# Attention with a triangular solve: two PSUM places for units of maxima, one for scores and turned-back sums, and an inverse that carries the diagonal

## The diff under test

Three edits.

1. *PSUM places.* Jobs of maxima (units and turns) alternate between `pb[0]` and `pb[2]` (`unit_bank`), and PE waits for DVE's reading of the job two before. Scores and turned-back sums all take `pb[1]`, and PE waits for ACT's reading of the turn just before.
2. *One opening flag a bank.* In a unit of several row groups only the first multiplication in each bank carries `start`.
3. *The inverse of D - E instead of I - E/D.* POOL fills the diagonal of `zb` with `rdb` instead of ones, which makes that instruction wait for the turned reciprocals and stand right ahead of the scaling of `xb`. The right sides are left unscaled: POOL's multiplication of `rn` with `rdn` goes, and `next_rows` becomes two additions without a wait between them instead of two multiplications and an addition. The semaphore `rd_ready` goes; `rr_ready` now counts two a block of rows.

```diff
         def turn_bank(kind, which):
-            return pb[1 + turn_of[kind, which] % 2]
+            return pb[1]
+
+        def unit_bank(k):
+
+            return pb[2 * (k % 2)]
 
         def bank_free(eng, kind, which):
 
-            at = turn_of[kind, which] - 2
+            at = turn_of[kind, which] - 1
...
-                nc.gpsimd.memset(zb[:, ss % 2, :, :].rearrange("p k i -> p (k i)")[:, 0:NB * NB:NB + 1], 1.0).then_inc(s["zb_ready"], 1)
...
             def scaled(ss):
                 par = ss % 2
                 g.wait_ge(s["rdb_ready"], ss + 1)
+                nc.gpsimd.tensor_copy(zb[:, ss % 2, :, :].rearrange("p k i -> p (k i)")[:, 0:NB * NB:NB + 1], rdb[:, :]).then_inc(s["zb_ready"], 1)
...
-                lk(nc.gpsimd.tensor_tensor(to, to, rsb[:, par, :, :, 0:HD], ALU.add))
-                g.wait_ge(s["rd_ready"], ss + 1)
-                nc.gpsimd.tensor_tensor(to, to, rdn[:, par, :].rearrange("p (b h) -> p b h", b=2).unsqueeze(3).broadcast_to([P, 2, H, HD]), ALU.mult).then_inc(s["rn_ready"], 1)
+                nc.gpsimd.tensor_tensor(to, to, rsb[:, par, :, :, 0:HD], ALU.add).then_inc(s["rn_ready"], 1)
...
-                if k:
-                    if jobs[k - 1][0] == "unit":
-                        pe.wait_ge(s["max_red"], units_of[k])
+                if k >= 2:
+                    if jobs[k - 2][0] == "unit":
+                        pe.wait_ge(s["max_red"], units_of[k - 2] + 1)
                     else:
-                        pe.wait_ge(s["qm_ready"], turns_of[k])
+                        pe.wait_ge(s["qm_ready"], turns_of[k - 2] + 1)
+                to = unit_bank(k)
...
-                                  start=True, stop=not last_block, skip_group_check=True)
+                                  start=m == 0, stop=not last_block, skip_group_check=True)
...
-                    wait_alone(pe, "rr_ready", 3 * ss + c, "passed_pe")
+                    wait_alone(pe, "rr_ready", 2 * (3 * ss + c), "passed_pe")
...
             def begin_inverse(ss):
                 par = ss % 2
                 v.wait_ge(s["r_evac"], 2 * ss + 2)
-                if ss >= 2:
-                    v.wait_ge(s["rn_ready"], ss - 1)
                 if ss:
                     v.wait_ge(s["xb_ready"], ss)
+                    v.wait_ge(s["zb_ready"], ss)
...
                 for e in range(2):
-                    lk(V.tensor_tensor(parity(rr[rows, :, :, :], e), parity(pacc[tile_of(c, e), :, :, :], e),
-                                       rdn[rows, par, :].rearrange("p (b g e) -> p b g e", b=2, e=2)[:, :, :, e].unsqueeze(3).broadcast_to([NB, 2, G2, HD]), ALU.mult))
-                V.tensor_tensor(rr[rows, :, :, :], rr[rows, :, :, :], rn[rows, par, :, :, :], ALU.add).then_inc(s["rr_ready"], 1)
+                    V.tensor_tensor(parity(rr[rows, :, :, :], e), parity(pacc[tile_of(c, e), :, :, :], e), parity(rn[rows, par, :, :, :], e), ALU.add).then_inc(s["rr_ready"], 1)
```

More of the change, by code:

```diff
@@ L111, in adaln_block @@
             "r_done", "rT_sb", "rn_ps", "r_evac",
-            "rd_ready", "rdb_ready", "xb_ready", "zb_ready", "pool_link", "rn_ready", "z_ready", "px_done", "acur", "acc_done", "rr_ready",
+            "rdb_ready", "xb_ready", "zb_ready", "pool_link", "rn_ready", "z_ready", "px_done", "acur", "acc_done", "rr_ready",
             "xa_ld", "xr_ld", "tab_ld",
@@ L841, in max_job @@
                     for g2 in range(G2):
-                        last = mm(pb[0][:, g2 * P:(g2 + 1) * P], mx[:, g2, :], identb[:, :], start=True, stop=True)
+                        last = mm(to[:, g2 * P:(g2 + 1) * P], mx[:, g2, :], identb[:, :], start=True, stop=True)
                     last.then_inc(s["mT_done"], 1)
@@ L856, in max_job @@
                     for hh in range(2):
-                        place = pb[0][:, hh * 512 + m * w:hh * 512 + (m + 1) * w]
+                        place = to[:, hh * 512 + m * w:hh * 512 + (m + 1) * w]
                         last = mm(place, qa[64 * hh:64 * hh + KR, par, bb, g0 + m, :], kall[64 * hh:64 * hh + KR, batch(s_, bb), g0 + m, c0:c0 + w],
-                                  start=True, stop=not last_block, skip_group_check=True)
+                                  start=m == 0, stop=not last_block, skip_group_check=True)
                 if last_block:
@@ L862, in max_job @@
                         for hh in range(2):
-                            last = mm(pb[0][:, hh * 512 + (m + 1) * w - P:hh * 512 + (m + 1) * w], identb[:, :], maskb[:, :], start=False, stop=True, skip_group_check=True)
+                            last = mm(to[:, hh * 512 + (m + 1) * w - P:hh * 512 + (m + 1) * w], identb[:, :], maskb[:, :], start=False, stop=True, skip_group_check=True)
                 last.then_inc(s["max_lg"], 1)
@@ L1240, in max_job @@
                     v.wait_ge(s["mT_done"], turns_of[k] + 1)
-                    V.tensor_tensor(qm[:, par, bb, :, :].rearrange("p g n -> p (g n)"), qa[:, par, bb, :, :].rearrange("p g n -> p (g n)"), pb[0][:, :],
+                    V.tensor_tensor(qm[:, par, bb, :, :].rearrange("p g n -> p (g n)"), qa[:, par, bb, :, :].rearrange("p g n -> p (g n)"), unit_bank(k)[:, :],
                                     ALU.add).then_inc(s["qm_ready"], 1)
@@ L1247, in max_job @@
                 v.wait_ge(s["max_lg"], units_of[k] + 1)
-                V.reduce_max(mraw[:, bb, :, g0:g0 + count, c0 // 512], pb[0][:, :].rearrange("p (e n) -> p e n", e=2)[:, :, 0:count * w].rearrange("p e (m n) -> p e m n", n=w),
+                V.reduce_max(mraw[:, bb, :, g0:g0 + count, c0 // 512], unit_bank(k)[:, :].rearrange("p (e n) -> p e n", e=2)[:, :, 0:count * w].rearrange("p e (m n) -> p e m n", n=w),
                              AX.X).then_inc(s["max_red"], 1)
@@ L1272, in begin_inverse @@
                 v.wait_ge(s["r_evac"], 2 * ss + 2)
-                if ss >= 2:
-                    v.wait_ge(s["rn_ready"], ss - 1)
                 if ss:
                     v.wait_ge(s["xb_ready"], ss)
+                    v.wait_ge(s["zb_ready"], ss)
                 lk(V.reciprocal(rdn[:, par, :].rearrange("p (b h) -> p b h", b=2), rsb[:, par, :, :, HD]))
-                v.sem_inc(s["rd_ready"], 1)
                 lk(V.transpose(rdb[:, :], rdn[:, par, :]))
```

## The computation

```python
logits = einsum('bhqd,bhkd->bhqk', rotary(q), rotary(k)) * scale
probs = softmax(logits + causal_mask)
L = eye(s) - tril(probs, -1)                      # unit lower triangular
rhs = diagonal(probs)[..., None] * v
A = solve_triangular(L, rhs, lower=True)
x = x + ga * (A_heads_joined @ Wd.T + bd)
h = layernorm(x) * (1 + cb) + sb
x = x + gb * (silu(h @ Wg.T) * (h @ Wu.T) @ Wd2.T + picked_experts(h))
```

## The kernel as it stood

| | us |
|---|---|
| median of three runs | 2095.23 |
| profiled execution | 2099.86 |
| its span | 2098.1 |
| PE busy (share of the span) | 1551.9 (74%) |
| DVE busy | 1617.7 (77%) |
| ACT busy | 569.6 (27%) |
| POOL busy | 162.8 (8%) |

### Profiler output for the unedited kernel

The page is one execution under the profiler, slowest core; times in us unless marked ns, Lnnn a source line. Parts: engine busy times, 40 slices in busy tenths (PEclk is TensorE's granted clock), DMA queues, the critical chain, the costliest instruction groups (busy, mean ns, idle before and its releaser), DMA issues.

```text
span 2098.1 us, 49956 instructions
## 1 busy us (share of the span) xinstructions
PE 1551.9 (74%) x21856; PEld 1046.4 (50%) x21856; DVE 1617.7 (77%) x3771; ACT 569.6 (27%) x810; POOL 162.8 (8%) x137
## 2 busy tenths in 40 slices
PE   5763566766876777778787788478887888878786
PEld 4432454443544444445354456345565655647455
DVE  5972888888487686776767765578889889898897
ACT  2001122222332233333333336122313223131330
POOL 1001111110111011000101101000000000000000
PEclk9775555665555655655655666578988989889898
DMA  4578222220122020220202022200000000000000
GB/s 147 120 161 152 59 60 59 60 59 29 40 59 51 11 59 22 39 52 10 52 10 52 22 32 53 81 2 1 6 2 6 4 4 6 1 6 1 6 6 6
DMA packets 130498, 84.31 MB, mean 40 GB/s; under 512 B 100710, under 2 KB 118248, under 8 KB 125800
## 3 DMA queue, kind: packets, MB, share of 16 engines
q1 hardware_dynamic: 130280, 81.11, 16.9%
HBM read 31.54 MB, written 49.28 MB: 39 GB/s over the span
## 4 chain that ended last, share of the span: by engine, by line
DVE 35%; PE 28%; issue 19%; DMA 6%; SPq 6%; ACT 3%; POOL 3%; DVEq 0%; POOLq 0%
DVE mraw L1248 5%; DVE zb L1296 5%; DVE tb L1291 5%; PE pb L1012 4%; DMA ed_d<-ed 3%; DVE iv L1360 3%; PE pb L1026 3%; PE pb L1037 3%; PE pb L927 2%; DVE sv L1353 2%; DMA cst<-ed_d 2%; PE pb L937 2%; DVE r L1436 2%; DVE su L1447 2%; POOL cst L555 1%
## 5 line engine op out<-in xcount | busy, mean ns | idle before, releaser
L1248 DVE TENSOR_REDUCE mraw<-pb 128x2 f32<-128x1024 f32 (+3 forms) x304 | 354.2, 1165 | 127.4 <-PE pb L863 84.9
L858 PE MATMUL pb<-kall,qa 48*128 48x512 bf16 (+3 forms) x768 | 165.5, 470 | 207.9 <-DVE mraw L1248 174.3
L634 ACT ACTIVATE et<-pb 128x1024 f32<-128x1024 f32 x224 | 228.5, 1023 | 301.8 <-PE pb L874 300.5
L1291 DVE TENSOR_TENSOR tb<-cst,zb 128x31 f32<-128x31 f32 (+15 forms) x496 | 192.5, 388 | 67.5 <-POOL cst L555 55.1
L1296 DVE TENSOR_TENSOR zb<-zb,tb 128x31 f32<-128x31 f32 (+15 forms) x496 | 198.2, 400 | 13.4
L907 PE MATMUL pb<-et,a_all 128*9 128x128 f32 x3584 | 202.9, 365 | 1.8 <-ACT et L634 1.3
L1026 PE MATMUL pb<-r,hoty 128*128 128x64 bf16 x3072 | 131.0, 212 | 65.1 <-DVE r L1436 54.9
L858 PEld LDWEIGHTS pb<-kall,qa 48*128 48x128 bf16 x768 | 38.1, 110 | 270.6 <-DVE mraw L1248 226.3
L1026 PEld LDWEIGHTS pb<-r,hoty 128*128 128x128 bf16 x3072 | 124.6, 111 | 76.8 <-DVE r L1436 57.3
L874 PE MATMUL pb<-qm,kall 50*128 50x128 bf16 x2304 | 158.4, 280 | 0.7 <-ACT ed L634 0.7
L1012 PE MATMUL pb<-h2T,down_s 128*128 128x512 f32 x256 | 133.4, 675 | 34.2 <-ACT su L709 34.2
(11 more groups left out here) (191 smaller groups left out, 2304.5 us busy)
## 6 DMA issues: line engine op xcount, KB each, us to landing
ed_d<-ed SPq DMA_DIRECT2D x32, 1024.0 KB, 4.5
cst<-ed_d SPq DMA_DIRECT2D x128, 64.0 KB, 4.9
qs_d<-qkp SPq DMA_DIRECT2D x48, 128.0 KB, 2.4
ks_d<-qkp SPq DMA_DIRECT2D x48, 128.0 KB, 2.4
qa<-qs_d SPq DMA_DIRECT2D x64, 96.0 KB, 2.6
kall<-ks_d SPq DMA_DIRECT2D x8, 672.0 KB, 21.0
xin<-L_attn_hidden_states SPq DMA_DIRECT2D x4, 512.0 KB, 8.0
out<-xs SPq DMA_DIRECT2D x8, 256.0 KB, 2.2
```

The source lines that it names most:

```text
L634: nc.scalar.activation(dst, src, ACT.Exp, scale=SCALE).then_inc(s["exp_done"], 1)
L858: last = mm(place, qa[64 * hh:64 * hh + KR, par, bb, g0 + m, :], kall[64 * hh:64 * hh + KR, batch(s_, bb), g0 + m, c0:c0 + w], start=True, ...
L1248: V.reduce_max(mraw[:, bb, :, g0:g0 + count, c0 // 512], pb[0][:, :].rearrange("p (e n) -> p e n", e=2)[:, :, 0:count * w].rearrange("p e ...
L1291: V.tensor_tensor(tb[:, 0:u, 0:w], xb[:, par, j:j + 1, u:].broadcast_to([P, u, w]), zb[:, par, 0:u, j:j + 1].broadcast_to([P, u, w]), ALU. ...
```

## Forecast, written ahead of the run

PE and DVE were taken to wait for each other at a single buffer, PE setting the pace in solves, DVE outside. 41 + 13 + 10 + 13 - 3 - 6 = 68 us off 2099.86 gave 2032, 2027 on the median's scale; range 1968 to 2082.

## Measured

Run time went down by 3.6%.

The changed kernel takes 2020.57 us, the median of four runs (2016.23 to 2027.96), against 2096.46 us of the kernel before in the runs taken with it: a ratio of 0.964, 95% interval 0.962 to 0.966, 75 us less. Forecast was 2027. The profiled execution is one of 2016.23 us with a span of 2014.4, 83.7 us shorter than that of before; it is the fastest of the four, and that of before lies above its median, so their differences add up to a little more than the 75.

What follows compares the result with a forecast made beforehand.

Steps and rivals of the forecast that it cites:

- D: Early steps: the second place for units removes most fill waits and half those for the known part; 13 us, bounds 5-21.
- A: Outside the solve stretches: a second place for units removes 85% of DVE's 48.2 us fill waits; 41 us, bounds 24-48.
- B: Inside the nine solve stretches: the second place wins part of PE's 32.6 us idle time; 13 us, bounds 4-22.
- The rival of the clock: Attention: PE's clock rises above 0.50 in the solves, blocks taking 1.18 instead of 1.88 us; 1983 us, chance 0.05.
- C: Solves: right sides without scaling drop the third operation of `next_rows`, 0.420 us, 48 times; 10 us gained, bounds 5-20.
- E: Diagonal: the clear becomes a copy ahead of POOL's multiply, 0.2 us in 15 steps; 3 us lost, bounds 2-10.
- F: Attention: with one place, scores and turned-back sums wait for ACT's reading just before; 6 us lost, bounds 0-53.
- the slower rival: Attention: one place makes scores and exponentials a ring bound by ACT, 0.35 us a chunk; 2122 us, chance 0.08.
- The first step, nothing: First step: DVE's fill waits belong to a stretch ending in a wait for data from memory, so no gain.
- meet at the turns of maxima: Attention: PE and DVE run a fixed order and meet there 32 times; argued against winning all waits (1986 us, chance 0.17).
- neither engine is over 0.8 busy outside the solves: Outside solves: argument for the rival that everything that waits is won, 109 us in all; 1986 us, chance 0.17.

Runs made afterwards that it cites:

- the last run: Changed kernel with three places for last-step scores, plus the inverse's first operations one slot later so POOL's multiply runs beside reductions; 2005.01 us, ratio 0.9582.

## Looking back

### Why the prediction was right

The forecast was 2027, 68 us by the sum; measured were 75. The main mechanism held, the single place of units as what PE and DVE lost time at. The sizes of the terms were off in both directions, one term (D) failed, and one cause, the clock, was left out of the sum; that the total came so near is partly luck.

- *A and B, the second place in the later steps, 41 + 13 = 54 us.* The places alone gave 78 us in steps 6 to 14 of a fast execution, and 4.6 more were paid there for scores, so A and B are worth up to 83; by the medians it is nearer 73 (66, and the 13 of the scores, less some 5 of the first step and 1 of the early ones). A was DVE's fill waits outside the solves, 48.2 us, of which 41 were to go. 17.7 us of them are left, so 30 went. Yet the time there fell by 50, from 506 to 456 us (both edits): DVE's other idle time fell by 7, and its busy time outside by 12, some of its work having moved into the solves (busy 124.4 us there for 127.0, although the operations dropped from `next_rows` had made up some 11). So A's total is near, but not by the waits that it was worked out from. B was taken as what PE idles in the solves and came out at 26 instead of 13. The step that failed is the one that held PE's busy time in the solves fixed at 227.5 us: it fell to 210.3, because the first blocks of most stretches now run at the upper clock level. The rival of the clock was given little on the evidence of a stretch without gaps at 0.50; that stretch is still at 0.50 (1138 to 1164 us, busy 26.2 of 26.2), but others are not. PE's idle time in the solves fell by 8.6, inside the bounds of 4 and 22; that is what B itself was worth, the other 17 being the clock's.
- *D, the early steps, 13 us.* This failed: 0.8 us, below the bound of 5. With both edits DVE's waits of the earlier trace rows are still there:

```profile
DVE rr L1313 <- PE pb L940: 11.2, 9, 2.9
DVE mraw L1251 <- PE pb L866: 9.5, 7, 3.9
```

 So the second place did not remove them, and they were not the price of the single one. The prediction took DVE as the bound there (239 of 279 us). The runs show both on the path: half reductions take 20 us off these steps (249.0 for 269.0), and 20 more blocks of PE add 32. PE's time saved at fills (44.4 us of waits, now 18.7) became in part waiting at turns:

```profile
PE pb L842 <- DVE esub L1268: 36.5, 6, 30.7
```

```profile
PE pb L845 <- DVE esub L1271: 52.7, 8, 33.5
```

 With the places alone PE idles 10 us less in these steps, but is busy 197.6 instead of 188.4 us, at a granted clock of 0.56 instead of 0.60. Two other kernels with one place for units stood at 0.58 (the new inverse alone 192 us, one place for scores 193), so half of that may be scatter; whether the clock kept D from showing is not tested.
- *C and E, 10 - 3 = 7 us.* Measured 15 alone. In the early steps 7.4 us, for the 6.3 of the prediction; in the later ones 3.3, for 2.5. The copy costs 0.2 us a wait (2.8 instead of 2.6), as estimated, but the last run, which took 17 us off the waits for POOL without a gain that can be told, suggests that they are not on the path, so E is near nothing. About 4 us of the 15 are not placed; 2.5 of them lie behind attention, where this edit does nothing.
- *F, one place for scores, 6 us.* It costs 13 alone. What was mis-sized is the last step: "PE's program has a fill and weighted sums, or more, between most pairs of scores" is not so where there are no units left. There the slower rival was right in mechanism, with a place of its own, 8 us, beside a lower clock. Waits of PE for ACT at scores and turned-back sums came to some 27 us in all, more than the 15 named as a test, and under the 50 at which the prediction was to be wrong.
- *The first step, nothing.* Up to its mark the profile is 4.6 us shorter. The six reductions ahead of its scores took 16.9 us from the start of the first to that of the last (142.71 to 159.57) instead of 21.2 (144.68 to 165.88): their fills no longer wait for each other's reductions. The second of them, before and now:

```profile
147.58 1.23 DVE L1248 TENSOR_REDUCE mraw<-pb 128x8 f32<-128x1024 f32 x1 [1.67 <-PE pb L863]
```

```profile
144.15 1.22 DVE L1251 TENSOR_REDUCE mraw<-pb 128x8 f32<-128x1024 f32 x1 [0.21 <-PE pb L866]
```

 The wait that ends the step was taken as fixed. It lasted about as long (26.2 us before, 28.0 now) but began earlier, and so hid nothing.
- *What the tests said.* Fill waits from 107 to 55.1 us (forecast 40 to 55), PE behind reductions 57 (under 70), solve stretches 234 (about 247), wait for `rr` 0.8 us (0.8), POOL 2.8 (2.8), clock in steps 6 to 14 0.63 (no more than 0.05 off 0.59). That both engines "meet at the turns of maxima" held too: it is where PE's wait grew.
- *Readings that were off.* That "neither engine is over 0.8 busy outside the solves" is not so: DVE was, 427.5 of 505.9 us from 490 to 1256, 0.84. And 1.18 us was not the price of one block but of five, all after 1295 us.

The errors partly cancel. Against the sum, A and B gave up to 29 us more (83 for 54), C and E 8, the first step 4.6; D gave 12 less, F took 7 more, and the two edits beside each other lose 6 (81 for 75). 68 + 41.6 - 25 = 84.6, where the two profiled executions differ by 83.7. Some of these figures are differences of profiles and some of medians, which are up to a dozen us apart for the places, so the agreement to 1 us means little.

### What to carry to other kernels

Two engines that each wait for the other at one buffer, both some three quarters busy, may gain from a second place; here it paid in the later steps and not in the early ones. Which engine sets the pace changes from stretch to stretch: split the waits by stretch before summing them. When a buffer is taken from one producer to serve another, look for the stretch in which that producer is alone: here most of the price was paid there, where the buffer was free again. A bound on idle time holds only at a constant clock; read PE's busy time and the granted clock of each stretch in both kernels, since here PE got faster in the later steps and slower at the end.

### What the runs showed of the hardware that was not expected

Doubling the fills raised PE's granted clock over steps 6 to 14 from 0.63 to 0.69, and halving DVE's reductions, with PE's work unchanged, also to 0.69 (in the kernel before from 0.59 to 0.66):

```profile
454.16:1058.43 604.27, 510.25 (x10116) 328.76 (x10120) 422.58 (x953) 249.17 (x323) 76.41 (x59) 0.69 0.22 47
```

PE's busy time for the same 10116 multiplications was 582, 552 and 510 us in before, the changed kernel and the one with half reductions. So what DVE saved came with a saving of PE as well. It is not so everywhere: over steps 1 to 5 the clock was 0.60 before and 0.58 in the changed kernel. Nor was it high wherever PE was busy: the first solve stretch of the changed kernel, PE busy 30.2 of 30.2 us, stood at 0.50, and the same stretch with doubled fills, busy 21.0 of 21.6, at 0.92.
